# Two coupled recurrences in parallel chunks: gate products one slot earlier, a shifted slope product, smaller first loads and another end check

**Profile.** How to read it: one execution, slowest core, us unless ns; L and a number is a source line. 1 busy time by engine, 2 the same in 40 slices (tenths; PEclk the granted TensorE clock), 3 DMA queues, 4 the chain that set the end, 5 groups by cost and what they waited for, 6 DMA issues and landing times.

```text
span 112.9 us, 3675 instructions; the slowest of 8 cores (111.9 to 112.9 us)
## 1 busy us (share of the span) xinstructions
PE 80.2 (71%) x1412; PEld 62.7 (56%) x1412; DVE 70.1 (62%) x301; ACT 56.1 (50%) x228; POOL 15.7 (14%) x39
## 2 busy tenths in 40 slices
PE   5999999777653457753777784688766868778900
PEld 2499988556533446643665673686655646565300
DVE  0138754556564644548665745358999999999410
ACT  5031257655444244352554644346897979783000
POOL 2000244223331111111333240000000000000000
PEclk9999999999999975599999999999999999999985
DMA  3970000000000000000000000000000000022000
GB/s 80 251 227 7 6 0 6 3 0 6 0 3 0 6 0 0 6 0 0 0 6 0 6 6 0 0 6 0 3 0 6 0 3 0 6 91 95 0 12 0
DMA packets 1460, 2.36 MB, mean 21 GB/s; under 512 B 160, under 2 KB 800, under 8 KB 1440
## 3 DMA queue, kind: packets, MB, share of 16 engines
q1 hardware_dynamic: 1440, 2.10, 6.5%
HBM read 1.58 MB, written 0.52 MB: 19 GB/s over the span
## 4 chain that ended last, share of the span: by engine, by line
DVE 42%; ACT 23%; PE 20%; issue 9%; POOL 0%; ACTq 0%; DVEq 0%; POOLq 0%
DVE mixed L591 12%; DVE mixed L610 9%; ACT h L421 7%; PE gates_bank L243 6%; DVE mixed L581 6%; PE acc L243 6%; ACT gates_bank L437 4%; ACT gates_bank L453 4%; DVE gated L600 4%; PE acc L295 3%; PE acc L298 3%; DVE slopes L616 3%; DVE moves L634 2%; ACT pre L445 2%; ACT h L426 2%
## 5 line engine op out<-in xcount | busy, mean ns | idle before, releaser
L243 PE MATMUL gates_bank<-h,w1h_sb 128*64 128x128 f32 x512 | 36.5, 282 | 10.3 <-ACT h L426 4.9
L243 PEld LDWEIGHTS gates_bank<-h,w1h_sb 128*64 128x64 f32 x512 | 28.3, 140 | 15.1 <-ACT h L426 10.0
L243 PE MATMUL acc<-h,second_sb 128*64 128x64 f32 x528 | 23.8, 235 | 12.6 <-DVE acc L570 8.3
L243 PEld LDWEIGHTS acc<-h,second_sb 128*64 128x64 f32 x528 | 19.5, 145 | 18.7 <-issue 10.1
L421 ACT ACTIVATE h<-mixed 128x128 f32<-128x128 f32 x32 | 8.9, 278 | 28.4 <-DVE mixed L591 28.4
L591 DVE SCALAR_TENSOR_TENSOR mixed<-h,leak,mixed 128x64 f32<-128x64 f32 x64 | 15.4, 285 | 4.5 <-ACT h L421 2.7
L610 DVE SCALAR_TENSOR_TENSOR mixed<-h,leak,gated 128x64 f32<-128x64 f32 x64 | 15.3, 285 | 0.3 <-ACT h L426 0.2
L426 ACT ACTIVATE h<-mixed 128x64 f32<-128x64 f32 x64 | 13.1, 224 | 3.7 <-DVE mixed L610 3.1
L581 DVE TENSOR_TENSOR mixed<-gates_bank,z 128x256 f32<-128x256 f32 x16 | 6.9, 429 | 11.2 <-ACT gates_bank L437 11.1
L570 DVE COPY acc<-xw 128x128 f32<-128x128 f32 x36 | 10.4, 289 | 2.8 <-ACT h L411 2.3
L411 ACT ACTIVATE h<-acc 128x128 f32<-128x128 f32 x31 | 8.5, 275 | 5.0 <-PE acc L243 4.8
(11 more groups left out here) (64 smaller groups left out, 65.1 us busy)
## 6 DMA issues: line engine op xcount, KB each, us to landing
first_sb<-first_dram SPq DMA_DIRECT2D x1, 388.0 KB, 3.1
second_sb<-second_dram SPq DMA_DIRECT2D x1, 384.0 KB, 5.1
out_dram<-out_cols SPq DMA_DIRECT2D x3, 128.0 KB, 2.0
third_sb<-third_dram SPq DMA_DIRECT2D x1, 256.0 KB, 5.8
w1z_sb<-w1z_dram SPq DMA_DIRECT2D x1, 256.0 KB, 6.2
w1h_sb<-w1h_dram SPq DMA_DIRECT2D x1, 256.0 KB, 6.3
out_dram<-out_cols SPq DMA_DIRECT2D x2, 64.0 KB, 1.6
```

The costliest lines, as they stand in the source:

```text
L243: done = nc.tensor.matmul(out_rows[TILE * i:TILE * (i + 1)], w[:, c, o * P + TILE * i:o * P + TILE * (i + 1)], rows, start=start, stop=Fal ...
```

**Starting point.**

| | before |
|---|---|
| time, median of 3 runs | 114.76 us (114.75 to 115.27) |
| the profiled execution's own time | 114.73 us |
| its span, from first to last instruction, slowest core | 112.9 us |
| TensorE busy | 80.2 us (71%) |
| VectorE busy | 70.1 us (62%) |
| ScalarE busy | 56.1 us (50%) |
| GpSimd busy | 15.7 us (14%) |
| chain that ended last, by engine | VectorE 42%, ScalarE 23%, TensorE 20%, issue 9% |

**Computes.**

```python
def layer0(x, h, Wx, Wh, b):
    # xw = x @ Wx + b
    h = tanh(xw_t + h @ Wh)
def layer1(h, z, W, b, alpha):
    # W is split into Wh (columns 0..D) and Wz (the rest), leak = 1 - alpha
    gate = sigmoid(h @ Wh.T + z_t @ Wz.T + b)
    h = tanh(h * leak + gate * z_t)

z   = x + layer0(x, cond, Wx, Wh, b0)
out = z + layer1(cond, z, W, b1, alpha)
```

**Modification.**

- LAG grows from 5 to 6. The products of the gates are issued 4 slots ahead of the step that uses them (before: 3), their sigmoid 2 slots ahead (before: 1), and VectorE multiplies the gates by z behind the mix of the step before, where it stood ahead of the mix of its own step.
- The slopes are the product over the last square of round 1 and the squares of the steps 0 to 6 of round 2 (before: the steps 0 to 7 of round 2). The product for step k-1 stands behind the mix of step k.
- The second load (384 KB: Wh and a quarter of x) is split in two (256 KB and 128 KB), and the first recurrent products of layer 0 stand ahead of the products of x for later steps. Two burst matmuls at the start are left out, and the banks of the gates are wiped and seeded one at a time.
- At the end, in place of two comparisons with flags that TensorE counts, VectorE subtracts; ScalarE takes the excess of the differences over 2^-17 (layer starts), or the sum of squares of the gate differences and its excess over 2^-34, summed along the row as it writes; TensorE adds 8 columns of such sums; VectorE tests the result against zero.
- The exact loop, which doesn't run when all agrees, is written with inner loops in TensorE's program.

```diff
 STORE_ENDS = 2, 4, 6, 7, 8
 BANK = 512
-BURST = 8
+BURST = 6
 DMA_INC = 16
 TILE = 64
 L0_STEPS = SWEEPS * STEPS
-LAG = 5
+LAG = 6
 
 ALONE = 5
 SLOPED = 2
 VECTORS = 4 * NC

-X_AHEAD = [(t + 2) % STEPS for t in range(-LEAD, 0)] + [(1 - LEAD) % STEPS]
+EXCESS_PARTS = [0, 1], [2, 3], list(range(4, 4 + PIECES))
+EXCESS = 4 + PIECES
+
+
+X_AHEAD = [(t + 3) % STEPS for t in range(-LEAD, -1)] + [(1 - LEAD) % STEPS, (2 - LEAD) % STEPS]

 def place(j):
...
@@ -208,14 +226,15 @@
         @block.sync
         def _(sp):
             sp.dma_start(first_sb[:, :], first).then_inc(first_loaded, DMA_INC)
-            sp.dma_start(second_sb[:, :], second).then_inc(second_loaded, DMA_INC)
+            sp.dma_start(wh_flat[:, :], wh).then_inc(wh_loaded, DMA_INC)
             sp.dma_start(third_sb[:, :], third).then_inc(third_loaded, DMA_INC)
+            sp.dma_start(fourth_sb[:, :], fourth).then_inc(fourth_loaded, DMA_INC)
...
+            def add_excess(column, start=False, stop=False):
+                return nc.tensor.matmul(count[0:1, 0:1], ones[:, :], excess[:, column:column + 1], start=start, stop=stop, skip_group_check=True)
 
             def fill(bank):
                 return nc.tensor.matmul(bank, idle[:, 0:P], idle[:, 0:bank.shape[-1]], start=True, stop=True, skip_group_check=True)
+
+            def wipe(p, xws):
+                pe.wait_ge(xw_ready, xws)
+                fill(gates_bank[p][:, 0:PIECE * NC * CHUNKS]).then_inc(wiped, 1)
...
             multiply_x(together, -LEAD % STEPS).then_inc(first_multiplied, 1)
             multiply_x(sum0(1 - LEAD), (1 - LEAD) % STEPS)
-            pe.wait_ge(second_loaded, DMA_INC)
-            multiply_x_ahead(0)
+            pe.wait_ge(wh_loaded, DMA_INC)
             for t in range(1 - LEAD, L0_STEPS):
                 recur0(t)
-                i = t + LEAD
+                if t == 1 - LEAD:
+                    pe.wait_ge(third_loaded, DMA_INC)
+                    multiply_x(sum0(t + 1), (t + 1) % STEPS)
+                i = t + LEAD - 1
                 if i < len(X_AHEAD):
-                    if i == 2:
-                        pe.wait_ge(third_loaded, DMA_INC)
+                    if i == 1:
+                        pe.wait_ge(fourth_loaded, DMA_INC)
                     multiply_x_ahead(i)
+
                 if t == 1:
-
-                    pe.wait_ge(xw_ready, len(X_AHEAD) + 2)
-                    for p in range(PIECES):
-                        wiped_bank = fill(gates_bank[p][:, 0:PIECE * NC * CHUNKS])
-                    wiped_bank.then_inc(wiped, 1)
-
-                since = t - (LAG - 3)
+                    wipe(0, 6)
+                if t == 2:
+                    wipe(1, 7)
+                if t == 3:
+                    wipe(2, 8)
+                    wipe(3, 8)
+
+                since = t - (LAG - 4)
...
+            for columns, part in enumerate(EXCESS_PARTS):
+                pe.wait_ge(weighed, columns + 1)
+                for column in part:
+                    done = add_excess(column, start=column == 0, stop=column == EXCESS - 1)
             done.then_inc(counted, 1)
...
+            def square_last():
+                nc.scalar.activation(squares[:, 0], state1(SLOPED - 1, STEPS - 1), ACT.Square).then_inc(squared, 1)
+
             def square(k):
                 act.wait_ge(h1_ready, h1_done(SLOPED, k))
-                nc.scalar.activation(squares[:, k % 2], state1(SLOPED, k), ACT.Square).then_inc(squared, 1)
+                nc.scalar.activation(squares[:, (k + 1) % 2], state1(SLOPED, k), ACT.Square).then_inc(squared, 1)
...
+            def seed_bias(p):
+                act.wait_ge(wiped, p + 1)
+                nc.scalar.activation(bank_piece(p), bias1[:, :, :, :], ACT.Copy).then_inc(seeded1, 1)
+
             def seed1(n, p):
 
-                if n in (1, 2, 3, 4):
+                if n <= 4:
                     act.wait_ge(gated_ready, job(n, p))
                 if n > 4:
                     act.wait_ge(gate_ready, job(n, p))
-                nc.scalar.activation(bank_piece(p), bias1[:, :, :, :] if n in (0, 3) else piece(pre, p), ACT.Copy).then_inc(seeded1, 1)
-
-            act.wait_ge(cleared, 1)
+                nc.scalar.activation(bank_piece(p), bias1[:, :, :, :] if n == 3 else piece(pre, p), ACT.Copy).then_inc(seeded1, 1)
+
+            def weigh_stretches(layer):
+                act.wait_ge(apart_made, 1 if layer == 0 else 3)
+                for i, sign in enumerate((1.0, -1.0)):
+                    weighed_i = nc.scalar.activation(unused[:, 2 * layer + i, :, 1:CHUNKS], (apart1 if layer else apart)[:, :, 1:CHUNKS], ACT.Relu,
+                                                     bias=limits[:, 0:1], scale=sign, accum_out=excess[:, 2 * layer + i:2 * layer + i + 1])
+                weighed_i.then_inc(weighed, 1)
+
+            def weigh_gates(p):
+                act.wait_ge(apart_made, (2, 4, 5, 6)[p])
+                nc.scalar.activation(unused_gates[:, p, :], apart_gates[:, p, :], ACT.Square, accum_out=square_sums[:, p:p + 1]).then_inc(summed_squares, 1)
+
+            act.wait_ge(cleared, 3)
             nc.scalar.activation(warm[:, :], ones[:, :], ACT.Sigmoid)
             act.wait_ge(first_loaded, DMA_INC)
             nc.scalar.activation(first_gate[:, :], bias1_cols, ACT.Sigmoid).then_inc(begun, 1)
             act.wait_ge(first_multiplied, 1)
             first_step0(-LEAD, together)
-            act.wait_ge(summed0, 1)
-            first_step0(1 - LEAD, acc0[(1 - LEAD) % 2])
-            for t in range(2 - LEAD, L0_STEPS):
+            for t in (1 - LEAD, 2 - LEAD):
+                act.wait_ge(summed0, t + LEAD)
+                first_step0(t, acc0[t % 2])
+            for t in range(3 - LEAD, L0_STEPS):
                 step0(t, t == L0_STEPS - 1)
                 if t == 1:
-                    act.wait_ge(wiped, 1)
-                    for p in (0, 1):
-                        seed1(0, p)
+                    act.wait_ge(bias_spread, 1)
+                    seed_bias(0)
                 if t == 2:
+                    seed_bias(1)
+                if t == 3:
+                    seed_bias(2)
+                    seed_bias(3)
                     act.wait_ge(mixed_ready, NC)
                     nc.scalar.activation(start1(1)[:, :, 1:CHUNKS], whole(together)[:, :, 0:CHUNKS - 1], ACT.Tanh).then_inc(begun, 1)
-                if t == 3:
-                    for p in (2, 3):
-                        seed1(0, p)
                 since = t - LAG
                 if 0 <= since < 3 * STEPS:
                     n, k = since // STEPS + 1, since % STEPS
+                    step1(n, k)
+
                     if n == SLOPED and k > 0:
                         square(k - 1)
-                    step1(n, k)
-                    if n == SLOPED and k == STEPS - 1:
-                        square(k)
-                    if k % PIECE == 1:
-                        seed1(n, k // PIECE)
-                since = t - (LAG - 1)
-                if 0 <= since < 3 * STEPS and since % PIECE == 0:
+                    if n == SLOPED and k == 0:
+                        square_last()
+                since = t - (LAG - 2)
+                if 0 <= since < 3 * STEPS:
                     n, p = since // STEPS + 1, since % STEPS // PIECE
-                    if n == 1:
-                        keep(p)
-                    gate_in_place(n, p)
-                if t == 27:
+                    if since % PIECE == 0:
+                        if n == 1:
+                            keep(p)
+                        gate_in_place(n, p)
+                    else:
+                        seed1(n, p)
+                if t == 28:
                     keep(0, last=True)
-                if t == 28:
+                if t == 29:
                     gate_in_place(4, 0)
-                if t == 29:
+                if t == 30:
                     step1(4, 0)
-                if t == 30:
+                    keep(1, last=True)
+                if t == 31:
                     step1(4, 1)
-                    keep(1, last=True)
             gate_in_place(4, 1)
             step1(4, 2)
             seed1(4, 0)
@@ -535,12 +581,20 @@
                         seed1(n, 3)
                     if n < ROUNDS and k in (4, 6):
                         seed1(n + 1, (k - 4) // 2)
+                    if n == ROUNDS and k == 4:
+                        weigh_stretches(0)
                     if k in (3, 5, 7):
                         open_gate(n + 1, (k - 3) // 2, after=n == ROUNDS)
+            weigh_gates(0)
             open_gate(ROUNDS + 1, 3, after=True)
-
-            act.wait_ge(act_told, 1)
-            act.sem_inc(act_told, -1)
+            weigh_stretches(1)
+            for p in range(1, PIECES):
+                weigh_gates(p)
+
+            act.wait_ge(summed_squares, PIECES)
+            nc.scalar.activation(excess[:, 4:EXCESS], square_sums[:, :], ACT.Relu, bias=limits[:, 1:2]).then_inc(weighed, 1)
+
+            act.wait_ge(checked, 1)
```

(97 more changed lines are left out.)

55 lines of the change are left out of this document (24 added, 31 removed).

**Estimate beforehand.** It took waits in each slot, not a full engine, to pace the shared part. Terms -6.4 - 1.5 - 0.5 + 1.2 - 0.5 - 2.4 + 0.3 = -9.8 us, cut to 9.0 us, gave 105.8 us, range 103.5 to 108.8.

**After the run.** Run time went down by 14.9%.

The changed kernel takes 98.44 us (97.90 to 98.60, 4 runs), the kernel before 114.88 us in the same comparison: a ratio of 0.851, 95% interval 0.844 to 0.857. The prediction was 105.8 us with a range of 103.5 to 108.8. The direction was right, and the gain of 16.4 us is almost twice the 9 us forecast. Executions in which one die ran longer at a lower clock, or which took over 1.5% more than the fastest of their kernel, stay out of the ratios: of the six executions of the changed kernel on record (96.99 to 98.60 us) the ratio uses 96.99, 97.76, 97.90 and 98.41 us, whose mean is 97.8 us.

A forecast was written before the change was run, and what follows sets the result against it.

The forecast's parts named there:

- The slope product: Round 2: squares taken a slot earlier, so the slope product no longer waits inside the ring; round 2 gives back 6.4 us.
- a ring: Round 2: tanh, square, slope product, seed and mix each wait for the one before; a slot takes 2.46 us.
- The deeper gates: Sigmoid and gate products further from their use; round 1 gives back 1.5 us, round 3 at most some 0.5 us.
- the length of a slot once the waits are gone: Shared part: some 1.65 us a slot in round 2, an estimated 1.45 us in round 1.
- its terms for rounds 2, 1 and 3: Shared part: gains of 8 x 0.8 = 6.4 us, 8 x 0.19 = 1.5 us and at most some 0.5 us.
- from the same gaps: Round 1: the slot estimated at 1.45 us from the gaps used for round 2, against two slots in 3.28 us before.
- VectorE's busy share: Round 2: VectorE busy 3.76 of 7.00 us, read as 1.32 us of work in a 2.46 us slot.
- The end check: End: one-column products replace 3.63 us of flag products, the 0.42 us reduction goes, ScalarE adds some 1.3 us; saves 2.4 us.
- The opening: Start: the wait for a 384 KB load until 6.74 us; 256 KB in its place save an estimated 0.5 us.
- One slot more of lag: Before layer 1 starts: the added slot of lag costs some 1.2 us.
- The way to a slower end: New end check finds a stretch apart, starts the exact loop: 16 steps of some 2 us, 140 us or more; slower 0.04.
- The 0.8 us held back: Whole kernel: part of the summed 9.8 us given back for waits the new order brings in, leaving 9.0 us.

**Why the prediction was right in direction and too small by seven microseconds.**

The main cause of the measured 16.4 us is that two chains of waits in the part where both layers run together went away, one behind the other, and that the slots then shrank until an engine was full: round 1 from 12.7 to 8.8 us, round 2 from 20.7 to 11.1 us. The kernel took 114.88 us before and 98.44 us after. With the shifted slope product as the only edit it took 107.78 us: round 2 fell from 20.7 to 13.6 us and stopped there, at 3.07 us for two slots. With everything changed except the slope product it took 108.57 us: round 1 fell from 12.7 to 8.8 us, but round 2 only to 18.8 us. With both, round 2 is 11.1 us.

**The slope product: the mechanism foreseen and right.** The prediction said that in round 2 tanh, square, slope product, seed and mix wait for each other in a ring, and that taking the square of a slot earlier opens it. With the slope product put back in the changed kernel, round 2 grew by 7.7 us on a core whose clock stayed up, and one turn of the ring measured 2.22 us. The size of this term was wrong, as told below, and the prediction did not see that the slope product alone would leave round 2 at 13.6 us, on the second chain.

**The deeper gates, foreseen but mis-sized.** The prediction gave them 1.5 us in round 1 and, as no slope stands in its slots, at most 0.5 us in round 3; they gave 3.9 and 1.8 us. What they removed is a chain through two in-order queues: sigmoid behind the odd step's tanh on ScalarE, product with z on VectorE, mix, next tanh. In the kernel before it is the chain that ended last in round 1 (start us, us, what):

```profile
24.54 0.28 ACT gates_bank L453
24.82 0.31 ACT pre L445
25.15 0.38 ACT gates_bank L437
25.55 0.44 DVE mixed L581
26.28 0.29 DVE mixed L591
26.66 0.28 ACT h L421
```

These are the seed of a bank, the copy kept for later, the sigmoid, the product with z, the mix and the tanh. With the sigmoid, its copy and its seed alone put one slot later, round 1 went from 8.8 back to 11.6 us, with VectorE idle for 1.08 us ahead of three of its four products with z and 0.68 us ahead of the last. With the product with z alone put back by its step it went to 10.25 us. The place of the sigmoid is the larger part. The products of TensorE four slots ahead, in place of three, stayed in both kernels, so they did not do it by themselves; whether they are needed was not run. Round 3 gained less than round 1 because a wait stayed at its end: its last two slots take 1.95 and 2.24 us, and TensorE stands idle for 0.91 us in them until ScalarE has made its copy for round 4; before, it stood idle there for 1.02 us.

**The step that failed: the length of a slot once the waits are gone.** The prediction put 1.65 us for round 2 and 1.45 us for round 1. Measured were 1.19 and 1.06 us. So its terms for rounds 2, 1 and 3 were 6.4, 1.5 and 0.5 us, where 9.6, 3.9 and 1.8 us were measured: 6.9 us too little in all, of a miss of 7.4 us. Two errors stand behind it.

- For round 1 it trimmed the old time "from the same gaps" in place of asking which engine fills up next. That figure stood in the trace of before, in the slots where layer 1 had not started and TensorE was busy 7.00 of 7.00 us (from 13 to 20 us). Its recurrent products there, in TensorE's timeline of the kernel before:

```profile
18.30 0.69 PE L243 MATMUL acc<-h,second_sb 128*64 128x64 f32 x16
18.81 0.61 PE L243 MATMUL gates_bank<-z,w1z_sb 128*64 128x128 f32 x8
19.36 0.69 PE L243 MATMUL acc<-h,second_sb 128*64 128x64 f32 x16
```

  They start 19.36 - 18.30 = 1.06 us apart, with one recurrent product and one half gate product in each slot, just the work of a later slot. After the change seven of round 1's eight slots are 1.06 to 1.07 us long, and a product of zeros ahead of each half gate product, which holds TensorE for 0.21 us, made them 1.27 us. With 1.06 us in the sum round 1 would have been forecast at 8.5 us, and it measured 8.8 us.
- For round 2 it took VectorE's busy share in a stretch where VectorE waited almost half of the time, busy 3.76 us in 7.00 us, as 1.32 us of work a slot, and added gaps. A busy span of an operation that nothing follows closely is longer than the place it takes in a full queue: the copy that seeds a bank lasts 0.29 us, and the mix behind it starts 0.20 us after it began (34.81 and 35.01 us in the kernel with the slope product put back). In the changed kernel VectorE is busy 8.21 of 8.62 us there, and a slot is 1.19 us, less than the floor that the prediction had worked out. The same 42 entries of VectorE in round 2 are 11.78 us busy before and 10.50 us after, since more of them overlap. The Trainium skill's page Perfetto Trace Analysis (Optimizing Scalar/DVE Operations) says of the fixed overhead of such an operation that the profiled latency is about twice the time for which the engine is busy with it, "since the write-acknowledgement half overlaps with the next instruction". By that rule, the trace agrees in the direction: 0.29 us shown against 0.20 us held.

**What it left out.** Round 4 became 0.9 us shorter: its steps 1 and 2 follow each other in 2.37 us where it was 3.25 us. And the slack in round 2 went with a fall of the clock. Before, the granted clock of core 0 fell to 0.50 to 0.74 in round 2, after a stretch in which TensorE was busy 2.25 of 5.00 us; after, it is 1.00 until the end check. With the slope product put back, a core whose clock fell took 2.4 us more over rounds 2 and 3 than a core whose clock stayed at 1.00. In the kernel before the fall cost little, as the waits were longer than what it took: round 3 took 12.04 us on a core at 1.00 and 12.19 us on one at 0.79, round 2 took 20.4 to 20.8 us on all eight cores, and its first slots, at 1.00, were as slow as 2.46 us. So the clock is a small part of the 16.4 us; it is a cost that short slots would have had to pay and did not.

**The end check: the number near, partly by luck.** Forecast 2.4 us, measured 2.8 us from the last tanh to the end of the span (10.75 to 7.96 us). From the last tanh to the end of the last test the time fell by 1.8 us, from 5.68 to 3.85 us, on all eight cores. The wide flag products of 3.63 us became 0.35 us and the reduction of 0.42 us went, as foreseen, but ScalarE's passes put 1.9 us on the path (1.44 us from the last tanh to TensorE's last run of sums before, 3.32 us after) where the prediction had 1.3 us. The other 0.95 us came behind the last test (5.07 to 4.12 us on the slowest core, 4.5 to 5.1 us and 3.7 to 4.3 us over all cores), for which the prediction had no term. Why that tail is shorter stays open; the code of the exact loop and the handing on of the verdict changed there too. None of this was run by itself.

**The opening, half right.** One slot more of lag was priced at 1.2 us and the smaller load at a gain of 0.5 us. The median core starts round 1 0.35 us later than before (20.38 against 20.03 us), but the slowest one 1.66 us later, and the metric is the slowest core. On it TensorE idled 0.90 us between the end of the shortened burst and the first load, and then its runs of sixteen f32 entries took 1.07 to 1.12 us up to 8.5 us and 0.89 us until 9.2 us, where other cores took 0.69 us. With the burst of 8 back, all cores start round 1 by 20.64 us and the kernel takes 97.28 us; the gain is between 0.5 us, by the means of the runs that the ratios use, and 1.2 us by the medians, and not proven. The split load and the slot of lag were not run by themselves.

**The way to a slower end** did not come about: the new check did not start the exact loop, which would show in the span. No run shows the 2 us a step that the prediction gave it.

**The 0.8 us held back** for waits that the new order would bring had little to stand on: rounds 5 to 8 lost 0.5 us, 0.2 us more than was priced, and no wait of that size is new in the shared part. A chance of 0.94 for faster was sound, but a range of 103.5 to 108.8 us whose lower end rests on a guessed slot time was too narrow.

**What to carry to other kernels.**

When a change removes the wait that sets a loop, don't trim the old period: find the next limit, and take it from a stretch of the same trace where an engine already runs without a wait, by the distance between starts and not by busy spans. In engines that take their work in order, an operation with no recent input can still be the slowest link when it stands behind a fresh one; move it a slot earlier together with the operation that uses it: either one left in place gave back a third to three quarters of round 1's gain here (1.4 us for the product with z, 2.8 us for the sigmoid, of 3.9 us). Two chains in one loop hide each other, so try each edit alone and each one taken back.

**What the runs showed of the hardware.**

- The same run of sixteen f32 entries (eight products) took 1.12 us or 0.69 us in the opening, from core to core, although the granted clock of the stretch reads 1.00. By the distance between starts it is 0.93 us (5.86 to 6.79 us, core 7 of the changed kernel) against 0.47 us (6.08 to 6.55 us, core 4), a factor of 2.0, that of the clock's two levels. On the slowest core the slow rate lasted from 4.95 to 9.2 us; with the longer burst it was over by 6.6 us on every core. The Trainium skill's page TensorE: Matmul & The Clock Gate (What's actually happening) says that "the default state is throttled, and activity releases the throttle", between 1.2 and 2.4 GHz, and that the watch over this activity does not restart with the kernel, so that the moment of the change varies. By that rule, the trace agrees, with the factor of 2.0 and with the spread between cores.
- A bfloat16 product of zeros with 256 columns shows 0.28 us, but holds the next product back by 0.21 us, and that is what it costs in a slot that TensorE fills.
- ScalarE's passes that sum as they write come with a second entry of 0.19 us each, which starts 0.31 us into the pass; a Square over 256 columns with its sum follows the one before it after 0.40 us. The timeline of the changed kernel, core 7:

```profile
90.18 0.41 ACT L496 ACTIVATE unused_gates<-apart_gates 128x256 f32<-128x256 f32 x1
90.49 0.19 ACT L496 ACTIVATION_READ_ACCUMULATOR unused_gates<-apart_gates 128x1 f32 x1
90.58 0.41 ACT L496 ACTIVATE unused_gates<-apart_gates 128x256 f32<-128x256 f32 x1
```
